# A block's three small transfers of softmax sums, asked for by ScalarE instead of SyncE

**Trace summary.** The page is one execution under the profiler, slowest core; times in us unless marked ns, Lnnn a source line. Parts: engine busy times, 40 slices in busy tenths (PEclk is TensorE's granted clock), DMA queues, the critical chain, the costliest instruction groups (busy, mean ns, idle before and its releaser), DMA issues.

```text
span 1769.2 us, 35583 instructions; the slowest of 8 cores (1746.5 to 1769.2 us)
## 1 busy us (share of the span) xinstructions
PE 1576.3 (89%) x11801; PEld 786.6 (44%) x11844; DVE 651.2 (37%) x913; ACT 1265.4 (72%) x1288; POOL 422.2 (24%) x402
## 2 busy tenths in 40 slices
PE   2998987899999998578888999999999968999997
PEld 1443543455545444223344544555545423444443
DVE  3894654444433565010243155122552121601001
ACT  3464875799989887689999988999989904440220
POOL 0653332212112232100420240002420421123101
PEclk9998998999999999889999999999999999999999
DMA  9968868465444555930122533445645568594412
GB/s 228 296 199 200 167 150 198 80 116 101 107 105 100 135 136 141 115 110 22 55 93 73 167 127 107 125 129 177 209 154 194 176 193 237 184 337 153 143 48 72
DMA packets 126377, 259.06 MB, mean 146 GB/s; under 512 B 28288, under 2 KB 71424, under 8 KB 120960
## 3 DMA queue, kind: packets, MB, share of 16 engines
q0 software_dynamic: 48128, 116.40, 28.4%
q1 hardware_dynamic: 78080, 140.39, 25.4%
HBM read 214.52 MB, written 77.73 MB: 165 GB/s over the span
## 4 chain that ended last, share of the span: by engine, by line
PE 57%; DMA 15%; ACT 9%; DVE 8%; issue 6%; SPq 3%; POOL 1%; DVEq 0%; ACTq 0%; POOLq 0%
PE ps L905 18%; PE ps L972 18%; PE ps L945 9%; ACT ring L1123 7%; PE ps L998 7%; DMA den<-pvcb 3%; PE ps L1042 3%; DMA csn<-pre_s 3%; DMA wbuf<-wv 2%; SPq L724 2%; DMA recb<-rec_s 2%; DMA lnT<-ln_s 1%; DMA k_fm<-pre_s 1%; PE ps L895 1%; PE ps L889 1%
## 5 line engine op out<-in xcount | busy, mean ns | idle before, releaser
L1123 ACT ACTIVATE ring<-ps,negB_t 128x1024 bf16<-128x1024 f32 x1024 | 1096.7, 1115 | 161.1 <-PE ps L945 128.5
L972 PE MATMUL ps<-ring,v_tm 64*65 64x512 bf16 x4096 | 629.8, 381 | 15.3 <-DVE pvcb L1354 14.2
L945 PE MATMUL ps<-qao,k_fm 64*128 64x512 bf16 x2048 | 417.5, 383 | 56.3 <-ACT ring L1123 55.5
L972 PEld LDWEIGHTS ps<-ring,v_tm 64*65 64x65 bf16 x4096 | 247.4, 108 | 238.6 <-issue 115.7
L945 PEld LDWEIGHTS ps<-qao,k_fm 64*128 64x128 bf16 x2048 | 126.0, 95 | 190.2 <-issue 125.2
L905 PE MATMUL ps<-k_fm,wbuf 64*128 64x512 bf16 x1312 | 190.1, 380 | 9.4 <-DVE k_fm L1240 9.4
L1278 DVE COPY csn<-ps 128x1024 f32<-128x1024 f32 x48 | 58.8, 1225 | 260.7 <-PE ps L905 237.4
L605 POOL TENSOR_TENSOR sq_t<-stg 128x512 bf16<-128x512 bf16 x48 | 51.3, 1068 | 329.4 <-DVE stg L1184 327.2
L905 PEld LDWEIGHTS ps<-k_fm,wbuf 64*128 64x128 bf16 x1312 | 76.7, 94 | 77.0 <-issue 43.3
L481 POOL DMA_DIRECT2D wbuf<-w1b_s x48 | 26.2, 545 | 350.3 <-PE ps L905 313.1
L1373 DVE TENSOR_TENSOR pvcb<-ps,pvcb 128x1024 f32<-128x1024 f32 x8 | 9.8, 1224 | 219.5 <-PE ps L998 198.3
(11 more groups left out here) (166 smaller groups left out, 1728.1 us busy)
## 6 DMA issues: line engine op xcount, KB each, us to landing
lnT<-ln_s POOLq DMA_DIRECT2D x24, 1024.0 KB, 6.8
wbuf<-w1b_s POOLq DMA_DIRECT2D x48, 512.0 KB, 4.8
pre_s<-csn SPq DMA_DIRECT2D x48, 512.0 KB, 5.0
k_fm<-x SPq DMA_DIRECT2D x24, 512.0 KB, 11.2
k_fm<-pre_s SPq DMA_DIRECT2D x24, 512.0 KB, 6.8
csn<-pre_s SPq DMA_DIRECT2D x24, 512.0 KB, 6.1
csn<-csk SPq DMA_DIRECT2D x32, 256.0 KB, 3.9
csn<-snk SPq DMA_DIRECT2D x32, 256.0 KB, 5.2
```

The costliest lines, as they stand in the source:

```text
L945: last = tensor.matmul(ps[:, b:b + 512], k_fm[half, p * S + kc * 128:p * S + kc * 128 + 128], q_t[half, (j % 2) * 512:(j % 2) * 512 + 512] ...
L972: last = tensor.matmul(pv_b[hh][0:65, :], v_tm[half, v0:v0 + 65], ring[half, r0:r0 + 512], start=(kc == 0 and k == 0), stop=(kc == KC - 1 ...
L1123: scalar.activation(ring[:, (n % RING) * 1024:(n % RING) * 1024 + 1024], ps[:, b:b + 1024], AF.Exp, bias=negB_t[:, p:p + 1], scale=0.125). ...
```

**Old kernel.**

- time, median of 3 runs: 1785.63 us (1781.85 to 1956.04)
- the profiled execution's own time: 1771.27 us
- its span on the slowest core: 1769.2 us
- PE busy: 1576.3 us (89%)
- ScalarE (ACT) busy: 1265.4 us (72%)
- VectorE (DVE) busy: 651.2 us (37%)
- the exps, L1123: 1024 of 1115 ns on average
- share of the chain of waits of the sums' transfer, den<-pvcb: 3%
- share of the chain of the broadcast, recb<-rec_s: 2%
- share of the chain of SyncE's key pieces, L724: 2%
- landing of the two transfers over rec_s, median: 3.6 us
- VectorE waited for the broadcast: 111.3 us, 18 times
- VectorE waited for the sums: 57.6 us, 14 times

**Computes.**

```python
qkv = (layernorm(x) @ Wqkv + bqkv)            # -> q, k, v: 16 heads of 64
q, k = rope(q), rope(k)
w = softmax(q @ k.T / sqrt(64))
out = (w @ v) @ Wo + bo
h = layernorm(x) + out
x = x + layernorm(h)
y = layernorm(x)
x = x + gelu(y @ w1 + b1) @ w2 + b2
```

**Patch.** The issues of pieces 1, 3 and 4, with the semaphores that they wait for, leave SyncE's program and stand in ScalarE's loop, each after the exp of the step at which it is listed. The copy, the reciprocal, the product and its store stay where they were.

```diff
@@ SyncE, in the loop over the events
-                if kind == "B" and k == 1:
-                    sync.wait_ge(sb.h("pvf"), i + 1)
-                    sync.dma_start(den8[:, :], pvc[64:65, :]).then_inc(sb.h("d8"), 16)
-                if kind == "B" and k == 3:
-                    sync.wait_ge(sb.h("r8"), i + 1)
-                    sync.dma_start(
-                        rec_s[i, :].rearrange("(p u) -> p u", u=8), rec8[:, :],
-                    ).then_inc(sb.h("rd"), 16)
-                if kind == "B" and k == 4:
-                    sync.wait_ge(sb.h("rd"), 16 * (i + 1))
-                    if i >= 1:
-                        sync.wait_ge(sb.h("ao"), i)
-                    sync.dma_start(
-                        recb[0:64, :], rec_s[i, :].partition_broadcast(64),
-                    ).then_inc(sb.h("rb"), 16)
@@ ScalarE, in the loop over the events, ahead of the exp's own part
                 if kind == "R3":
                     third_norm(i, 1)
+                if kind == "B" and k == 1:
+                    scalar.wait_ge(sb.h("pvf"), i + 1)
+                    scalar.dma_start(den8[:, :], pvc[64:65, :]).then_inc(sb.h("d8"), 16)
+                if kind == "B" and k == 3:
+                    scalar.wait_ge(sb.h("r8"), i + 1)
+                    scalar.dma_start(
+                        rec_s[i, :].rearrange("(p u) -> p u", u=8), rec8[:, :],
+                    ).then_inc(sb.h("rd"), 16)
+                if kind == "B" and k == 4:
+                    scalar.wait_ge(sb.h("rd"), 16 * (i + 1))
+                    if i >= 1:
+                        scalar.wait_ge(sb.h("ao"), i)
+                    scalar.dma_start(
+                        recb[0:64, :], rec_s[i, :].partition_broadcast(64),
+                    ).then_inc(sb.h("rb"), 16)
                 if kind != "S":
                     continue
```

**Outcome.** Run time went up by 2.1%.

| | before | after |
|---|---|---|
| time, median | 1784.16 us (4 runs) | 1821.35 us (4 runs) |
| ratio, 95% interval | | 1.0207 (1.0169 to 1.0244) |
| the profiled execution's own time | 1771.27 us | 1818.22 us |
| its span on the slowest core | 1769.2 us | 1816.4 us |
| first to last exp, mean of 8 cores | 1239.3 us | 1272.9 us |

The kernel is 37.2 us slower, a ratio of 1.0207. That it is slower is clear of the noise; whether by more than 2% is not, since the interval has 2% inside it.

A forecast was written before the change was run, and what follows sets the result against it. The prediction took ScalarE's exps to set the pace in attention where no projections are interleaved, with PE and ScalarE near full elsewhere. 1785.6 + 45 us of cost - 22 us returned gave about 1808 us, range 1770 to 1850.

The forecast's parts named there:

- Issues, 42 us of ScalarE's time, half of it showing: In ScalarE's loop: three issues a block, each as long as on SyncE, take 1.3 us a block, 42 us over 32 blocks.
- Waits, 48 us: In ScalarE's loop: about 1 us a block short for the reciprocal, some 0.5 us for its way to memory; 48 us.
- Half of it absorbed by slack: In the attention stage: ScalarE's slack of 104.3 us takes perhaps half of the 90 us of cost; 45 us remain.
- The slow landings stay if they come from loaded DMA engines: Landings of up to 17.4 us between 600 and 800 us: if from loaded DMA engines, they stay and ScalarE waits.
- 22 us come back: SyncE leaves the waits, small transfers stop queueing behind its work: a quarter of some 88 us in the chain returns.
- The way to the other side, 1752 us,: Slow landings come from SyncE's queue and order, issues mostly hidden: two thirds of 88 us return against some 25 us cost.

**Why the prediction held, and where its sum was off.**

**The cause.** ScalarE, whose exps set the pace with PE, is blocked ahead of an exp by two waits that SyncE used to sit out: for VectorE's reciprocal at step 12 and for the reciprocals' landing in memory at step 15. In the changed kernel they hold the exps for 46.0 + 20.1 = 66 us a core (mean of 8), the issues behind them included, and the stretch of the exps is 33.6 us longer. Giving the four pieces behind the reciprocal more steps (18, 24, 29 and 31 instead of 12, 15, 22 and 24) cut these holds to 3.7 + 4.7 us with all issues still on ScalarE. The kernel then ran at 0.984 of the time of before; with the same steps and SyncE asking it ran at 0.987, the intervals overlapping. So with room for the waits the engine that asks costs nothing measurable.

**How the 37 us divide.** Put into the kernel before, the waits alone cost 0.76%, about 14 us. Three small issues a block on ScalarE alone cost 0.11%, with an interval that includes no change. Waits and issues together cost 1.44%, about 26 us. The remaining 11 us are not shown: the intervals overlap (up to 1.019, from 1.0169), and the traces of this kernel and of the changed one show the same holds (66 us) and stretches of the exps that differ by only 2.2 us. A candidate, argued only, is that the real transfers now start when ScalarE comes to them: the reciprocals go out 0.81 us after they are ready, where SyncE took 0.07 us (means of 8 cores).

**The forecast** was 1808 us, slower by 22 us; it was 1821.35 us, slower by 37 us. The side and the main mechanism (moved waits hold up the exps and cost more than the freed SyncE brings) were right, and the time is inside the range. The ratio of 1.0207 lies on the line between "within 2%" (chance 0.62) and "slower by over 2%" (0.32), so the runs do not decide between these two. The sum came out 15 us low, and not every term was right:

- *Issues, 42 us of ScalarE's time, half of it showing.* Missed. More than half of the issues ended beside the exp ahead of them; between 800 and 1000 us, where ScalarE is the limit, it was busy with exps for 194.08 us after and 194.47 us before. Only issues that come when no exp is under way stand bare, 14 us a core. The step that failed is taking an issue's duration as time of the engine that issues it.
- *Waits, 48 us.* Near the 52 us that the two waits held the exps for without the bare issues, but by luck. The forecast had ScalarE about 1 us short in every block at step 12. On the slowest core it was 11 waits of 51.8 us in all, the longest 10.7 us; the other blocks had none. They come when a transfer lands late, or when VectorE is still busy. Of the 46.0 us a core at step 12, 40.3 us (8 waits) came where VectorE itself had waited for the sums to land, and 5.6 us (4 waits) where it was busy: in one block it ran nine operations of rope and norm first, so that the reciprocal started only 6.7 us after the sums were asked for (648.20 to 654.94 us) and the next exp was held for 1.58 us. At step 15 the forecast set 3.6 us against three exps, but that is the median of two transfers together, the store and the broadcast; the store alone, for which ScalarE waits, landed in 2.3 us (median, core 0 before). The 20.1 us there are 5.6 waits a core, 3.6 us each on average, and not 0.5 us in each block.
- *Half of it absorbed by slack.* Right in size: 66 us of holds made the stretch of the exps 33.6 us longer. The waits for scores fell from 122.2 to 104.0 us a core, and one wait of 14.7 us for the exps' bias went away. The share is no constant: with the waits alone, 55 us of holds made the stretch 15.2 us longer.
- *The slow landings stay if they come from loaded DMA engines.* Right in the main. On its own queue the longest landing of the sums is 15.4 us after 17.4 us. The Trainium skill's page "DMA: Bandwidth & Descriptors", section "Issuing engines are not separate DMA queues", says that transfers of all issuing engines run on the same 16 DMA engines and interleave; by that the longest landings stay, and this trace agrees. Landings of over 10 us became somewhat fewer, 3.3 a core after 4.5, and the median improved from 4.7 to 3.1 us (means of 8 cores).
- *22 us come back.* Missed; this is what made the sum low. No run shows it in the changed kernel, which was if anything slower than the one with the waits and small extra issues on ScalarE and all three real transfers still with SyncE (1.0207 against 1.0144). The freed SyncE found its other work not ready any sooner: the 258 us a core that it waited for the reciprocal before are gone, and its waits for three other results of VectorE (csn, stg and qao) rose from 429 to 912 us. The sums' transfer moved alone made the kernel 0.9% faster, 15 us, but the mean span of the cores did not change (1758.2 against 1759.6 us), and the cause was not settled. Whether that gain is also in the changed kernel is open: with this transfer taken back the ratio was 1.020, with an interval from 1.0075 to 1.0328.
- *The way to the other side, 1752 us,* had slow landings from SyncE's own queue. For the most part they were not, and the gains did not come.

So the cost was forecast at 45 us where the stretch of the exps grew by 34 us, and 22 us were taken off for which nothing came back. The two errors partly cancel.

A belief formed on the way fell as well: that ScalarE waits long because it asks for the sums late. It asks 4.57 us after the copy where SyncE took 1.02 us, yet the reciprocal ends only 0.8 us later (10.45 against 9.65 us after the copy, means of 8 cores), and with SyncE asking again the waits were no shorter, 47.4 + 27.1 us.

**What to carry to other kernels.**

Move a transfer's issue to a busy engine only where its semaphore is surely met when the engine gets there: then it was free here, and with a wait that binds it cost the wait and the issue. Judge such a wait by its longest cases and not by its median: here 17 waits a core, of up to 11.4 us, made up the 66 us. Before counting on the freed engine, see whether anything waits for it; here it only waited elsewhere. The Trainium skill's page "DMA: Bandwidth & Descriptors", section "Rules for kernel authors", advises to issue early, compute, and wait late; the runs agree, since six to nine more steps ahead of the waiting pieces took a loss of 2.1% to none, and the later steps alone gained about 1.3% with SyncE too (interval 0.1 to 2.5%).

**What the runs showed of the hardware.**

- A transfer's issue of 0.32 to 0.51 us (medians) on ScalarE's queue runs beside the exp of 1.1 us ahead of it. Ninety-six small ones on a core, without waits, cost 0.11% (0.9993 to 1.0028). Behind a wait, in the timeline shown, the next exp came 0.48 and 0.63 us after the issue's start.
- 8.3 MB of extra traffic, 3% more, written while the exps ran, cost about 0.4%: 1.0055 with it and 1.0011 without it. The intervals of the two just overlap; the mean span of the 8 cores rose by 11.7 and 3.3 us.
